# Graph layer and attention block on one core: head by blocks, 125-row transfers cut in two, tile block numbers moved

**Trace summary.** How to read it: one execution, slowest core, us unless ns; L and a number is a source line. 1 busy time by engine, 2 the same in 40 slices (tenths; PEclk the granted TensorE clock), 3 DMA queues, 4 the chain that set the end, 5 groups by cost and what they waited for, 6 DMA issues and landing times.

```text
span 2112.3 us, 34362 instructions
## 1 busy us (share of the span) xinstructions
PE 2015.6 (95%) x12526; PEld 1890.7 (90%) x12526; DVE 1308.7 (62%) x2437; ACT 720.0 (34%) x1062; POOL 972.4 (46%) x893
## 2 busy tenths in 40 slices
PE   6999999777899999999999999999999999999997
PEld 5877776336899999999999999999999999999995
DVE  5897666764555556665665555666566555566565
ACT  2113343531333333333333333333333333333342
POOL 2565546740444444444444444444444444444444
PEclk9999999769899999999999999999999999999998
DMA  4457766771111211122111121112211112111121
GB/s 153 155 180 248 251 234 178 206 245 57 68 64 65 84 63 63 63 78 88 66 65 63 64 82 63 63 63 77 89 66 64 63 64 83 63 63 63 61 77 42
DMA packets 58408, 208.66 MB, mean 99 GB/s; under 512 B 6988, under 2 KB 11116, under 8 KB 45298
## 3 DMA queue, kind: packets, MB, share of 16 engines
q1 hardware_dynamic: 45074, 164.42, 21.5%
q0 software_dynamic: 13280, 43.53, 6.9%
HBM read 184.83 MB, written 23.09 MB: 98 GB/s over the span
## 4 chain that ended last, share of the span: by engine, by line
PE 78%; DMA 7%; DVE 5%; POOL 1%; ACT 1%; issue 1%; SPq 0%; DVEq 0%; POOLq 0%; ACTq 0%
PE ps L1214 23%; PE ps L1216 22%; PE ps L1215 22%; PE ps L1423 5%; DMA msg<-h_table,row_i 4%; PE ps L1473 3%; DMA brel<-in_b_rel 3%; POOL msg L515 1%; DVE msg_l L792 1%; DMA h_table<-hout 1%; ACT msg_h L601 0%; DVE ht_l L792 0%; DVE w_l L1160 0%; PE ps L1381 0%; PE ps L1290 0%
## 5 line engine op out<-in xcount | busy, mean ns | idle before, releaser
L1214 PE MATMUL ps<-z_h,w_h 128*128 128x314 f32 x2048 | 641.4, 313 | 3.7 <-DVE acc L1067 3.7
L1216 PE MATMUL ps<-z_h,w_l 128*128 128x314 f32 x2048 | 630.4, 308 | 0.0
L1215 PE MATMUL ps<-z_l,w_h 128*128 128x314 f32 x2048 | 627.9, 307 | 0.0
L523 POOL TENSOR_TENSOR w_l<-w_raw,w_h 128x512 fp32r<-128x512 f32 x256 | 335.3, 1337 | 223.2 <-ACT w_h L601 218.9
L1214 PEld LDWEIGHTS ps<-z_h,w_h 128*128 128x128 f32 x2048 | 386.5, 189 | 5.8 <-DVE acc L1067 3.9
L1215 PEld LDWEIGHTS ps<-z_l,w_h 128*128 128x128 f32 x2048 | 387.5, 189 | 0.2
L1216 PEld LDWEIGHTS ps<-z_h,w_l 128*128 128x128 f32 x2048 | 386.0, 188 | 0.0
L554 POOL TENSOR_TENSOR prob<-prob,srec 125x400 f32<-125x400 f32 x160 | 136.5, 853 | 501.4 <-DVE srec L1090 501.4
L1067 DVE TENSOR_TENSOR acc<-acc,ps 128x314 f32<-128x314 f32 x512 | 239.3, 478 | 112.6 <-PE ps L1216 112.2
L693 ACT ACTIVATE prob<-prob 125x400 f32<-125x400 f32 x160 | 86.0, 538 | 526.3 <-DVE prob L1086 526.3
L580 POOL TENSOR_TENSOR zacc<-zacc,zsq 128x628 f32<-128x628 f32 x128 | 197.3, 1542 | 140.9 <-ACT zsq L718 140.9
(11 more groups left out here) (223 smaller groups left out, 3464.7 us busy)
## 6 DMA issues: line engine op xcount, KB each, us to landing
w_raw<-in_wz_w SPq DMA_DIRECT2D x64, 1024.0 KB, 4.8
wq_raw<-in_wq_t SPq DMA_DIRECT2D x32, 1024.0 KB, 6.7
h_table<-hout SPq DMA_DIRECT2D x80, 250.0 KB
wr_raw<-in_w_rel_t SPq DMA_DIRECT2D x68, 256.0 KB, 8.3
brow<-bqk_rows SPq DMA_DIRECT2D x32, 195.3 KB
wkv<-in_w_kv SPq DMA_DIRECT2D x4, 1024.0 KB, 8.2
brel<-in_b_rel SPq DMA_DIRECT2D x16, 250.0 KB
msg<-h_table,row_i POOLq DMA_INDIRECT x166, 5.3
```

The source lines that it names most:

```text
L523: pool.tensor_tensor(w1_l[f][:, h, :], w1_raw[:, h, :], w1_h[f][:, h, :].bitcast(F32), ALU.subtract).then_inc(S["w1_lo"], 1)
L1214: pe.matmul(dst, lh, rh, start=start, stop=False)
L1215: pe.matmul(dst, lh, rl, start=False, stop=False)
L1216: return pe.matmul(dst, ll, rh, start=False, stop=stop)
```

**Timings so far.**

| what | value |
| --- | --- |
| median of 3 runs | 2115.08 us (2114.57 to 2116.11) |
| the profiled execution's own time | 2114.42 us |
| its span in the trace | 2112.3 us |
| TensorE busy | 2015.6 us, 95% of the span |
| VectorE busy | 1308.7 us, 62% |
| mean granted clock of TensorE, as a share of full speed | 0.971 |
| chain that ended last: TensorE / DMA / VectorE | 78% / 7% / 5% |
| VectorE's waits for `brel`, first 460 us | 20.3 us in 5 waits |
| GpSimd's waits for stores of the table, first 460 us | 19.6 us in 3 waits, the longest 13.4 us |
| VectorE busy from 100 to 140 us | 39.62 of 40 us |

**Computes.**

```python
n = layernorm(x)                                          # (625, 512)
H_all = einsum('rod,nd->rno', W_rel, n) + b_rel[:, None]  # 16 relations
agg = segment_sum(H_all[rel, tails], heads) + segment_sum(H_all[rel + 8, heads], tails)
x = x + relu(n @ W_self.T + b_self + agg)
x = x + ffn(layernorm(x))                                 # keys, queries, two gated layers
```

**Change tried.** Three things change. In the head, x is normalised block by block; the weights of relation 0 are loaded on ScalarE's queue and their low part is computed by GpSimd, not VectorE. Each transfer of 125 rows becomes one of 112 and one of 13 rows, and the broadcasts into 125 partitions (`brel`, `brow`, `b2b`) become broadcasts into 128. The tiles' block numbers are computed early on, in relation 1, and no longer with the sorted rows; the first half's rows are unpacked a few blocks earlier.

```diff
+CUTS = ((0, 112), (112, RB))
 ...
     def _(sp):
         for b in range(NB):
-            sp.dma_start(xin[:, b, :], x[b * RB:(b + 1) * RB, :]).then_inc(x_in[b], 16)
-        sp.dma_start(colc[:, :], cols).then_inc(S["cols_in"], 16)
+            for lo, hi in CUTS:
+                sp.dma_start(xin[lo:hi, b, :], x[b * RB + lo:b * RB + hi, :]).then_inc(x_in[b], 16)
 ...
-            sp.dma_start(brel[:, k, :], b_rel[bass.ds(r, 1), :].to_broadcast([RB, D])).then_inc(brel_in[k], 16)
-
-        for kb in range(KB):
-            load_wr(0, 0, kb)
+            sp.dma_start(brel[:, k, :], b_rel[bass.ds(r, 1), :].to_broadcast([128, D])).then_inc(brel_in[k], 16)
 ...
-                sp.dma_start(h_table[j // R][row:row + RB, :], hout[:, j % 2, b, :])\
-                    .then_inc(h_saved[j % 2][b], 16)
+                for lo, hi in CUTS:
+                    sp.dma_start(h_table[j // R][row + lo:row + hi, :], hout[lo:hi, j % 2, b, :])\
+                        .then_inc(h_saved[j % 2][b], 16)
 ...
-            sp.dma_start(out[b * RB:(b + 1) * RB, :], o[:, b, :]).then_inc(S["out_done"], 16)
+            for lo, hi in CUTS:
+                sp.dma_start(out[b * RB + lo:b * RB + hi, :], o[lo:hi, b, :]).then_inc(S["out_done"], 16)
 ...
     (GpSimd)
+        for kb in range(KB):
+            pool.wait_ge(S["wr_hi"], kb + 1)
+            pool.tensor_tensor(wr_l[:, 0, kb, :], wr_raw[:, 0, kb, :], wr_h[:, 0, kb, :].bitcast(F32),
+                               ALU.subtract).then_inc(S["wr0_lo"], 1)
+
-        pool.wait_ge(S["edges_in"], 48)
+        pool.wait_ge(S["edges_in"], 96)
 ...
     (ScalarE)
+        for kb in range(KB):
+            act.dma_start(wr_raw[:, 0, kb, :], w_rel_t[0, :, kb * D:(kb + 1) * D]).then_inc(wr_in[0][kb], 16)
 ...
+        sdev(0)
+        sdev(1)
+        split_wr(0, (0,))
+        hi_xn(0)
+        sdev(2)
+        split_wr(0, (1,))
+        hi_xn(1)
 ...
     (VectorE)
+        def stats(b):
+            dve.wait_ge(x_in[b], 32)
+            link(dve.bn_stats(stat[:, b, :], xin[:, b, :]))
+            link(dve.bn_aggr(mv[:, b, :], stat[:, b, :]))
+            dve.tensor_scalar(var1[:, b:b + 1], mv[:, b, 1:2], LN_EPS, None, ALU.add).then_inc(S["ln_var"], 1)
 ...
+        stats(0)
+        stats(1)
+        normal(0)
+        stats(2)
+        normal(1)
+        lo_xn(0)
 ...
             drain(n)
+            if n < NB + 3:
+                tile_blocks(n - NB - 1)
 ...
-                if n == SORT_AT[SN - 1] + 1:
+                if n == SORT_AT[SQ - 1] - 1:
                     unpack_rows(0)
-                if n == SORT_AT[SN - 1] + 2:
-                    unpack_blocks(0)
 ...
     (TensorE)
+        for b in range(3):
+            transpose_block(b)
 ...
                 mm.then_inc(S["table_mm"], 1)
+                if n < 2:
+                    transpose_block(n + 3)
                 if n == 1:
                     column_sums()
```

More of the change, by code:

```diff
@@ L131, in build_layer @@
     tile_block = graph.put("tile_block", [1, 2, MC], I32)
-    brel = graph.put("brel", [RB, 2, D])
+    brel = graph.put("brel", [128, 2, D])
     hout_at = graph.at
@@ L220, in build_layer @@
     brow_at = att.at
-    brow = att.put("brow", [RB, UC])
+    brow = att.put("brow", [128, UC])
     assert lm.at <= brow_at
@@ L247, in build_layer @@
     x1r = tail.put("x1r", [RB, NB, D])
-    b2b = tail.put("b2b", [RB, D])
+    b2b = tail.put("b2b", [128, D])
     hss, hsd, hrn = (tail.put(n, [RB, NB]) for n in ("hss", "hsd", "hrn"))
@@ L254, in build_layer @@
         "edges_in", "cols_in", "consts", "pad_zero", "dve", "ln_var", "ln_sd", "rows_ready", "rows_t", "xn_hi",
-        "xn_lo", "a1_ready", "wr_hi", "wr_lo", "table_mm", "hout_ready", "edge_cols", "blocks_ready",
+        "xn_lo", "a1_ready", "wr_hi", "wr0_lo", "wr_lo", "table_mm", "hout_ready", "edge_cols", "blocks_ready",
         "val_step", "vals_ready", "cs_mm", "cs_ready", "rank_mm", "hots_ready", "vals_hot", "sort_mm", "unpacked",
@@ L287, in build_layer, with low_done @@
     A1_AT = KEYS_AT[-1] + 2 * MR
+    def low_done(i, kb):
+        return (S["wr0_lo"], kb + 1) if i == 0 else (S["wr_lo"], KB * (i - 1) + kb + 1)
     RL = 28
@@ L329, in load_brel @@
         def load_brel(r, k):
-            sp.dma_start(brel[:, k, :], b_rel[bass.ds(r, 1), :].to_broadcast([RB, D])).then_inc(brel_in[k], 16)
-        for kb in range(KB):
-            load_wr(0, 0, kb)
+            sp.dma_start(brel[:, k, :], b_rel[bass.ds(r, 1), :].to_broadcast([128, D])).then_inc(brel_in[k], 16)
         for n, a in enumerate((src, dst, etype)):
-            sp.dma_start(ei[:, n, :], a.rearrange("(p t) -> p t", t=ET)).then_inc(S["edges_in"], 16)
+            for lo, hi in CUTS:
+                sp.dma_start(ei[lo:hi, n, :], a[lo * ET:hi * ET].rearrange("(p t) -> p t", t=ET))\
+                    .then_inc(S["edges_in"], 16)
         load_brel(0, 0)
@@ L340, in _ @@
         sp.dma_start(bself[:, :], b_rel[R2:R2 + 1, :]).then_inc(S["bself_in"], 16)
+        sp.dma_start(colc[:, :], cols).then_inc(S["cols_in"], 16)
         def next_wr(i, kb):
@@ L345, in next_wr @@
                 sp.wait_ge(S["wr_hi"], KB * i + kb + 1)
-                sp.wait_ge(S["wr_lo"], KB * i + kb + 1)
+                sp.wait_ge(*low_done(i, kb))
                 load_wr(i + 2, i % 2, kb)
@@ L381, in _ @@
         sp.wait_ge(S["x1_ready"], NB)
-        sp.dma_start(x1_stash.rearrange("(b p) d -> p b d", p=RB), x1[:, :, :]).then_inc(S["x1_saved"], 16)
+        stash = x1_stash.rearrange("(b p) d -> p b d", p=RB)
+        for lo, hi in CUTS:
+            sp.dma_start(stash[lo:hi, :, :], x1[lo:hi, :, :]).then_inc(S["x1_saved"], 16)
         sp.wait_ge(S["bq_ready"], 1)
@@ L403, in load_brow @@
         def load_brow(v):
-            sp.dma_start(brow[:, :], bqk_rows[:, bass.ds(v * UC, UC)].to_broadcast([RB, UC]))\
+            sp.dma_start(brow[:, :], bqk_rows[:, bass.ds(v * UC, UC)].to_broadcast([128, UC]))\
                 .then_inc(S["brow_in"], 16)
@@ L428, in _ @@
         sp.wait_ge(S["h_mm"], HO * (U - 1) + HH)
-        sp.dma_start(b2b[:, :], b2.to_broadcast([RB, D])).then_inc(S["fin_in"], 16)
-        sp.wait_ge(S["x1_saved"], 16)
-        sp.dma_start(x1r[:, :, :], x1_stash.rearrange("(b p) d -> p b d", p=RB)).then_inc(S["fin_in"], 16)
+        sp.dma_start(b2b[:, :], b2.to_broadcast([128, D])).then_inc(S["fin_in"], 16)
+        sp.wait_ge(S["x1_saved"], 32)
+        for lo, hi in CUTS:
+            sp.dma_start(x1r[lo:hi, :, :], stash[lo:hi, :, :]).then_inc(S["fin_in"], 16)
         for b in range(NB):
             sp.wait_ge(S["o_ready"], b + 1)
-            sp.dma_start(out[b * RB:(b + 1) * RB, :], o[:, b, :]).then_inc(S["out_done"], 16)
-        sp.wait_ge(S["out_done"], 16 * NB)
+            for lo, hi in CUTS:
+                sp.dma_start(out[b * RB + lo:b * RB + hi, :], o[lo:hi, b, :]).then_inc(S["out_done"], 16)
+        sp.wait_ge(S["out_done"], 32 * NB)
     @block.gpsimd
@@ L507, in _ @@
                 for b in range(NB):
-                    pool.wait_ge(h_saved[k][b], 16 * (R // 2) * (d + 1))
+                    pool.wait_ge(h_saved[k][b], 32 * (R // 2) * (d + 1))
             for n in range(MD):
@@ L529, in _ @@
         pool.wait_ge(S["lm_mm"], 1)
-        pool.wait_ge(S["x1_saved"], 16)
+        pool.wait_ge(S["x1_saved"], 32)
         for a in (at_h, at_l):
@@ L601, in hi, with sdev, hi_xn @@
             nc.scalar.activation(dst, source, ACT.Copy).then_inc(S[done], 1)
-        act.wait_ge(S["ln_var"], 1)
-        nc.scalar.activation(sdev1[:, :], var1[:, :], ACT.Sqrt).then_inc(S["ln_sd"], 1)
+        for kb in range(KB):
+            act.dma_start(wr_raw[:, 0, kb, :], w_rel_t[0, :, kb * D:(kb + 1) * D]).then_inc(wr_in[0][kb], 16)
+        def sdev(b):
+            act.wait_ge(S["ln_var"], b + 1)
+            nc.scalar.activation(sdev1[:, b:b + 1], var1[:, b:b + 1], ACT.Sqrt).then_inc(S["ln_sd"], 1)
+        def hi_xn(n):
+            b = n % NB
+            act.wait_ge(S["rows_t"], n + 1)
+            hi(xn_h[:, :, b * RB:(b + 1) * RB], ps[:, b, 0:KB * RB].rearrange("p (k n) -> p k n", k=KB), "xn_hi")
         def split_wr(i, pieces):
@@ L616, in split_wr @@
                 hi(wr_h[:, k, kb, :], wr_raw[:, k, kb, :], "wr_hi")
[L618 to L621, removed]
+        sdev(0)
[5 more added lines that the diff above has]
+        hi_xn(1)
+        sdev(3)
+        split_wr(0, (2,))
+        hi_xn(2)
+        sdev(4)
+        split_wr(0, (3,))
+        hi_xn(3)
+        hi_xn(4)
         split_wr(1, range(KB))
@@ L653, in _ @@
             split_msg(t)
-        act.wait_ge(S["ln_var"], 2)
+        act.wait_ge(S["ln_var"], NB + 1)
         nc.scalar.activation(vn[:, :, :], vn[:, :, :], ACT.Sqrt).then_inc(S["ln_sd"], 1)
         for b in range(NB):
-            act.wait_ge(S["rows_t"], NB + b + 1)
-            hi(xn_h[:, :, b * RB:(b + 1) * RB], ps[:, b, 0:KB * RB].rearrange("p (k n) -> p k n", k=KB), "xn_hi")
+            hi_xn(NB + b)
         act.wait_ge(S["hid_mm"], 1)
@@ L687, in _ @@
```

(65 more changed lines are left out.)

**Predicted.** Most of the span, the attention block, was taken as bound by TensorE, with transfers setting the ends of four places. The terms 15 + 6 + 6 + 5 + 1 = 33 us gave 2082 us, range 2064 to 2099.

**After the run.** Change in run time: -1.1%.

The changed kernel takes 2091.34 us (2090.21 to 2094.34, 4 runs) against 2115.6 us: a ratio of 0.9888, with a 95% interval from 0.9875 to 0.9902, so 24.3 us less, where 33 were forecast. The span of the profiled execution is 2088.2 us, 24.1 less.

What follows compares the result with a forecast made beforehand.

Steps and rivals of the forecast that it cites:

- Relations 8 to 15: Table stage: bias loads of 19.40 us fall to some 6 and land in time; 15 of VectorE's 20 us wait come off.
- The last table store: Before the second half's gathers: the store, 10.78 us and holding them up, falls to 4 to 5 us, giving 6 us.
- The head: Kernel's start: first product moves from 21.87 to near 14 us, the sort's chain on GpSimd moves less; 6 us gained.
- the three reasons forecast: Head: x on all engines, weights on their own queue, VectorE rid of low parts; first product near 14 us.
- The block numbers: Moving them takes some 2 us off a stretch in which VectorE is full; 1 us gained.
- The stores to `out`: Kernel's end, from 2099.80 us, nothing else running: spread over all engines instead of five, they give 5 us.
- The slower outcome: SyncE issues up to 4.58 us priced per transfer: 90 us cost against 30 gained, about 2145 us; chance of slower 0.03.

**Why the prediction was right in direction and range, and 9 us too large.**

The main cause is the one forecast: transfers of 125 rows used five of the core's sixteen DMA engines, and cut into 112 and 13 rows they use nearly all. The kernel before, with its transfers alone changed, took 2092.45 us, 22.6 us under it; the whole change took 24.3 off, and all of the change but the transfers 4.4. The share of busy engines shows the count: 0.32 (5/16) when only stores of 125 rows ran, 0.81 with 112 and 13 (0.89, some 14 of 16, in the fullest half microsecond), and 0.07 (1/16) when the same stores were cut into 113 and 12, which made the kernel 38 us slower. The Trainium skill, in DMA: Bandwidth & Descriptors, section Why a DMA increments its semaphore by 16 and not by 1, states the rule behind this: the engines used are the largest number up to 16 that divides the slowest dimension of both sides. By this rule 125, 113 and 112 rows get 5, 1 and 16 engines, and the traces here agree for 5 and 1, and come near 16 with 112 and 13 rows.

From the two traces, the 24.1 us of span were gained in this order: 4.1 up to the end of relation 0 (the head), 3.1 up to that of relation 8, 12.8 up to the last block of the table, 2.9 lost again among the second half's gathers, 1.4 in the attention block, which is within its spread, and 5.6 in the stores to `out`. The terms of the forecast, 33 us in all, one by one:

**Relations 8 to 15, 15 us forecast, 12.8 measured.** This term was what VectorE would no longer wait for a relation's bias row, which is loaded from HBM into all partitions. The loads now land 5.4 us after their issue, where 6 were forecast. The size was near, but the reading was too narrow: the bias load was taken to be late because of its own 125 rows. With the bias rows alone put back into 125 partitions the kernel took 2090.63 us, and with the stores of the relations' blocks to the table alone put back to 125 rows 2090.03: neither loses anything. With all transfers put back VectorE again waited 20.1 us for bias rows. Only these two kinds of transfer differ in that stage, so it takes both. A count per relation, an estimate, makes the sizes plausible. It supposes that both kinds use the same five engines, and that weights and gathers are spread over all sixteen; no view shows which engines a transfer used. With all transfers whole, each of the five engines carries 250 KB of stores, 50 KB of bias rows, and its sixteenth of the weights (64 KB) and of about nine gathered tiles (144 KB): 508 KB, or some 24 us at 22 GB/s for one engine, as in the first 5 us of the stores to `out` (in the stage itself, 254 GB/s at a share of 0.76 make 21 for each busy engine). The kernel before took 22 to 26 us per relation, TensorE needs about 19. With the bias rows alone whole it is 338 KB and 16 us. With the stores alone whole it is 474 KB and 22 us, and indeed from relation 9 on the bias loads of that kernel are issued 20.4 to 22.1 us apart. But they are loaded two relations ahead, the lag against the changed kernel had grown to no more than 8.2 us at the last of them, and VectorE waited for one only, 4.1 us. So, by this count, the stores are the greater part of the load, and the bias rows are what made it tell within eight relations; that split is argued and not measured.

**The last table store, 6 us forecast, 2.9 lost.** This is the step that failed. Gathers of table rows for the second half of the edge sums start when the last block of the table is stored, and the forecast took it that gathers which start earlier end earlier. The store did come back sooner and these gathers started 25.7 us earlier, 5.7 more than the lead that the table had. But TensorE's order puts the product of n with the self weights (the self product, 60 matmuls and 15.3 us) ahead of the first sum of that half. While the gathers waited for the store this product cost little; now it became the wait itself. The buffers, eight for gathered tiles and eight for their split parts, filled, and GpSimd, ScalarE and VectorE stood still for 4.8 to 11 us. With the five blocks of this product moved behind later tiles the kernel took 2084.05 us, 7.3 less than the changed kernel, in the median of four runs of which one kept none of the gain. A second part of the loss, 4.1 us between gathers 100 and 120 (counted over the 166), is a slower issue on GpSimd: 12 of these 20 gathers took over 1.2 us, against 3 in the kernel before. It goes with the stall. In the four traces where GpSimd had stood longest for VectorE's splits in the 16 gathers before (4.2 to 6.6 us), 8 to 13 of the 20 were that slow; in the other four (1.2 to 2.7 us), the one with the product moved among them, 1 to 3. Why a gather's issue is slow then was not tested.

**The head, 6 us forecast, 4.1 measured, and not by the new head.** The first product of the table moved from 21.87 to 14.93 us, as forecast near 14. But the old head with the new transfers has it at 15.05, so that of the three reasons forecast the arrival of x on all engines is enough, and that the time came out was in part luck. Where the transfers stayed whole the new head did bring the first product to 17.47 us, and the end of relation 0 forward by 2.6 us. With the new transfers it ends relation 0 later by 2.3 us than the old head. The forecast named one reason, GpSimd's four subtractions ahead of the sort: GpSimd starts on the edges at 17.81 us with them and at 13.94 without. It missed another: TensorE's first nine products come 0.43 us apart in the new head and 0.23 in the old, and TensorE comes to the sort's sums at 23.29 us, just as GpSimd's input for them is ready (23.25). How the 2.3 us divide between the two stays open.

**The block numbers, 1 us forecast, about 2.3 measured.** From the end of relation 4 to that of relation 5 the kernels which compute the tiles' block numbers in the old place take 20.9 us, and those with the new place 18.3 and 18.6. From 100 to 140 us, where VectorE is busy nearly all the time, the old place had made TensorE wait 2.3 us for a weight's low part. That wait is gone, and so is a fall of TensorE's granted clock behind it: 0.83 of full speed from 130 to 140 us before, 1.00 after. In that stretch of the kernel before TensorE stood idle from 130 to 132 us, and from 132 to 136 us the clock was 0.56 to 0.59, near the lower of its two levels (1.2 of 2.4 GHz). With the new transfers, these 2.3 us just pay for what the new head loses.

**The stores to `out`, 5 us forecast, 5.6 measured.** The count of engines from the DMA share gave this one outright. (The forecast had nothing but these stores run there; VectorE's last additions still took 1.18 us beside them.)

The slower outcome that the forecast weighed, that SyncE's issues of up to 4.58 us are a price of each transfer, did not come about: with twice as many stores in the queue, weights were mostly issued in 0.35 us. The long issues were a backlog, and they came back (4.36 us) when the table's stores were made whole. Its sum was also wrong: 90 us of cost against 30 of gain would have given about 2175 us, and not 2145.

**What to carry to other kernels.**

Read the DMA share where one kind of transfer runs alone: a share of k/16 gives the number of engines that it uses, and a row count that 16 divides, with the remainder as a transfer of its own, brought in most of the rest here. One clogged group of engines is the sum of all transfers on it; relieving one of two kinds can be enough, and which one is hard to tell from the chain, which names only the last to arrive. Before counting a removed wait as gain, look at what other engines did in program order during that wait, for what was hidden in it comes to light.

**What the runs showed of the hardware that was not expected.**

One DMA engine alone moved 28 GB/s in the stores of 113 rows. Five together moved 109, or 22 each, in the first 5 us of the stores of 125 rows, and 126 to 128, or 25 each, from 2105 to 2111 us, when all five stores were under way.

The issue of one gather on GpSimd took mostly about 0.95 us, and at times 1.2 to 1.45, many in a row. In the profiled execution of the kernel with the self product moved the last 46 gathers took 66.2 us, and not 58.3 as in the changed kernel; that execution took 8 to 10 us more than the three others of its kernel, which have no profile. From 330 to 440 us in the changed kernel, the 13 gathers over 1.2 us had on average 0.76 us of VectorE's two-input subtraction (`msg_l`) beside them, and the 48 under 1.0 us had 0.38. The Trainium skill, in SBUF — State Buffer, section SBUF: two separate sides, states that a VectorE operation with two inputs in SBUF and a GpSimd operation that reads SBUF lock each other out of a shared pair of ports. The overlaps agree with it in direction, but weakly, as a longer issue also has room for more overlap, and no run here tested it.
